# Result buffers, token numbers and tile order in the experts stage of a two-layer block

### What does this kernel compute?

```python
def _L1_ffn_ref(x, w_up, w_down, b_up, b_down, w_router):
    TOP_K = 2
    logits = jnp.einsum('bsd,ed->bse', x, w_router)
    top_vals, top_idx = jax.lax.top_k(logits, TOP_K)
    router_weights = jax.nn.softmax(top_vals, axis=-1)
    up = jnp.einsum('eud,bsd->bseu', w_up, x) + b_up
    h = jax.nn.gelu(up, approximate=False)
    down = jnp.einsum('edu,bseu->bsed', w_down, h) + b_down
    sel = jnp.take_along_axis(down, top_idx[..., None], axis=2)
    return jnp.einsum('bskd,bsk->bsd', sel, router_weights)
...
x = x + _L0_xattn_ref(...)
x = x + _L0_ffn_ref(...)
x = x + _L1_xattn_ref(...)
x = x + _L1_ffn_ref(_layernorm(x, axis=-1), ...)
```

### What was edited?

It acts on the experts stage and on what feeds it:

- `d_y` has four buffers in place of two, each with a semaphore of its own.
- VectorE no longer copies gates and token numbers two tiles ahead. The gates are read from `d_xt`, and the token numbers are copied just before `d_y` is written, once the adds of the tile four before have landed.
- The buffer of `d_xt` is loaded again only after `d_y` was written from it.
- GpSimd waits, before a tile's adds, for those of the tile two before it, and reads one value of the table in place of two: for the first tile of an expert, and for the first filling tile, it stands for the adds of the tile just before; for others it asks for nothing.
- Up to eight filling tiles have dummy rows of their own, behind the output, and blocks of their own in `rows`, which are written at the start of the third stage. The table takes four more steps on VectorE.

```diff
@@ -39,7 +39,9 @@
 TILES = (2 * B * S + E * (TT - 1)) // TT // 2 * 2 + 2
 REGION = B * S + TT
 SPARE = E * REGION
-COLUMNS = 4
+SPARES = TILES - B * S * 2 // TT
+DEEP = 4
+COLUMNS = 3
 KMAX = B * S // TT
 WCOLS = 2 * FF + FC + D
 HIGH = 0xFFFFF000
...
             feed_forward0(nc, sem, X, xg, P, halves, epsilons, passed, weights, W, W1r)
         if "C" in phases:
-            rows = nc.dram_tensor("rows", (SPARE + TT, ROW), F32, kind="Internal").ap()
+            rows = nc.dram_tensor("rows", (SPARE + SPARES * TT, ROW), F32, kind="Internal").ap()
...
@@ -1024,29 +1030,34 @@
         do(v.tensor_tensor(cand[:], cand[:], first[:], ALU.add))
         do(v.tensor_tensor(cand[:], cand[:], begun[:], ALU.mult))
         do(v.tensor_reduce(entry[:, 1:2], cand[:], AX_X, ALU.add))
-        do(v.tensor_scalar(spare[:], past[:, E - 1:E], float(SPARE), None, ALU.mult))
+        do(v.tensor_scalar(spare[:], ends[:, E - 1:E], P("part"), -float(TT), ALU.subtract, ALU.mult))
+        do(v.tensor_scalar(spare[:], spare[:], float(SPARE), None, ALU.add))
+        do(v.tensor_tensor(spare[:], spare[:], past[:, E - 1:E], ALU.mult))
         do(v.tensor_tensor(entry[:, 1:2], entry[:, 1:2], spare[:], ALU.add))
         do(v.tensor_copy(entryi[:, 0:2], entry[:]))
 
         do(v.tensor_tensor(first_tile[:, 0:E], begins[:], begun[:], ALU.mult))
-        do(v.tensor_tensor(first_tile[:, E:E + 1], past[:, E - 1:E], P("part"), ALU.mult))
-        do(v.tensor_reduce(before[:, 1:2], first_tile[:], AX_X, ALU.add))
-        do(v.tensor_scalar(before[:, 0:1], before[:, 1:2], 1.0, None, ALU.add))
+        do(v.tensor_tensor(first_tile[:, E:E + 1], past[:, E - 1:E], ends[:, E - 1:E], ALU.mult))
+        do(v.tensor_reduce(before[:], first_tile[:], AX_X, ALU.add))
+        do(v.tensor_scalar(is_first[:], before[:], P("part"), None, ALU.is_equal))
+        do(v.tensor_scalar(before[:], P("part"), float(DEEP - 1), None, ALU.add))
         do(v.tensor_copy(beforei[:], before[:]))
 
-        do(v.tensor_scalar(beforei[:], beforei[:], 1, 5, ALU.logical_shift_right, ALU.logical_shift_left))
-        do(v.tensor_scalar(entryi[:, 2:4], beforei[:], 16, None, ALU.add))
+        do(v.tensor_scalar(beforei[:], beforei[:], 2, 5, ALU.logical_shift_right, ALU.logical_shift_left))
+        do(v.tensor_tensor(beforei[:], beforei[:], is_first[:], ALU.mult))
+        do(v.tensor_scalar(entryi[:, 2:3], beforei[:], 16, None, ALU.add))
+        return n[0]
 
     def pad(eng, experts):
 
         eng.wait_ge(t_step, 1)
         for e in experts:
             row = eng.value_load(filli[0:1, e:e + 1], min_val=e * REGION, max_val=e * REGION + B * S)
-            eng.dma_start(rows[bass.ds(row, TT)], padding).then_inc(padded, 16)
+            eng.dma_start(rows[bass.ds(row, TT)], padding[0:TT]).then_inc(padded, 16)
 
     def spread(sp):
 
-        sp.wait_ge(t_step, 27)
+        sp.wait_ge(t_step, STEPS)
         sp.dma_start(in_dram, entryi[:]).then_inc(table_out, 16)
         sp.wait_ge(table_out, 16)
         sp.dma_start(table[:], in_dram.rearrange("t c -> (t c)").unsqueeze(0)).then_inc(table_in, 16)
@@ -1175,7 +1186,7 @@
                 load(1, 1, None)
                 sp.dma_start(earlier[:], before).then_inc(consts_in, 16)
                 sp.dma_start(number[:], tokens).then_inc(consts_in, 16)
-                sp.dma_start(rows[SPARE:SPARE + TT], padding).then_inc(consts_in, 16)
+                sp.dma_start(rows[SPARE:SPARE + SPARES * TT], padding[TT:]).then_inc(consts_in, 16)
                 with sp.Fori(1, G // 2) as h:
                     load(2 * h, 0, h)
                     load(2 * h + 1, 1, h)
...
-        gates = [sb(f"d_gates{p}", [128, TB]) for p in range(4)]
-        y = [sb(f"d_y{p}", [128, TB, D]) for p in range(2)]
+        y = [sb(f"d_y{p}", [128, TB, D]) for p in range(DEEP)]
...
@@ -1635,11 +1645,13 @@
             def _(sp):
                 def load(q, t, k, first):
 
-                    row = sp.value_load(table[0:1, bass.ds(COLUMNS * t + 1, 1)], min_val=0, max_val=SPARE)
+                    row = sp.value_load(table[0:1, bass.ds(COLUMNS * t + 1, 1)], min_val=0,
+                                        max_val=SPARE + (SPARES - 1) * TT)
                     if not first:
                         hold(sp, rows_in[k], 16 * q, passed)
                         hold(sp, xT_done, t - 3, passed)
-                        hold(sp, ends_kept, 2 * (t - 3), passed)
+                        hold(sp, number_kept, t - 3, passed)
+                        hold(sp, y_done, TB * (t - 3), passed)
                     sp.dma_start(xt[k][:], rows[bass.ds(row, TT)].rearrange("(j p) c -> p j c", p=128)).then_inc(rows_in[k], 16)
 
                 for k in range(4):
@@ -1650,33 +1662,42 @@
 
             @block.gpsimd
             def _(pool):
-                for p in range(2):
-                    pool.dma_start(out[B * S + p * TT // 2:B * S + (p + 1) * TT // 2],
-                                   padding[p * TT // 2:(p + 1) * TT // 2, 0:D]).then_inc(added[p], 16)
+                for p in range(DEEP):
+                    at, end = p * TT // DEEP, (p + 1) * TT // DEEP
+                    pool.dma_start(out[B * S + at:B * S + end], padding[at:end, 0:D]).then_inc(added[p], 16)
+
+                def rounds_of(t, k, back):
+
+                    if type(t) is int:
+                        return (t - back) // DEEP + 1
+                    return loop[0] + (1 if k >= back else 0)
 
                 def step(t, k):
+                    hold(pool, number_kept, t + 1, passed)
                     hold(pool, y_done, TB * t + TB, passed)
-
-                    for p in range(2):
-                        earlier = pool.value_load(table[0:1, bass.ds(COLUMNS * t + 2 + p, 1)], min_val=16,
-                                                  max_val=16 * TB * TILES // 2 + 16)
-                        hold(pool, added[p], earlier, passed)
+                    if later(t, 2):
+                        hold(pool, added[(k - 2) % DEEP], 16 * TB * rounds_of(t, k, 2) + 16, passed)
+                    before = pool.value_load(table[0:1, bass.ds(COLUMNS * t + 2, 1)], min_val=16,
+                                             max_val=16 * TB * TILES // DEEP + 16)
+                    hold(pool, added[(k - 1) % DEEP], before, passed)
                     for j in range(TB):
                         nc.gpsimd.indirect_dma_start(
                             out, bass.IndirectOffsetOnAxis(ap=numbers[k][:, j:j + 1].bitcast(U32), axis=0),
-                            y[k % 2][:, j, :], None, compute_op=ALU.add).then_inc(added[k % 2], 16)
-                over_tiles(pool, step)
-                for p in range(2):
-                    pool.wait_ge(added[p], 16 * TB * TILES // 2 + 16)
+                            y[k][:, j, :], None, compute_op=ALU.add).then_inc(added[k], 16)
+                loop = [None]
+                for t in range(4):
+                    step(t, t)
+                with pool.Fori(1, TILES // 4 - 1) as q:
+                    loop[0] = q
+                    for k in range(4):
+                        step(4 * q + k, k)
+                for k in range(4):
+                    step(TILES - 4 + k, k)
+                for p in range(DEEP):
+                    pool.wait_ge(added[p], 16 * TB * TILES // DEEP + 16)
 
             @block.vector
             def _(dve):
-                def keep_ends(k, loaded):
-
-                    dve.wait_ge(rows_in[k], loaded)
-                    nc.vector.tensor_copy(gates[k][:], xt[k][:, :, D]).then_inc(ends_kept, 1)
-                    nc.vector.tensor_copy(numbers[k][:], xt[k][:, :, D + 1].bitcast(I32)).then_inc(ends_kept, 1)
-
                 def keep_weights(t, k):
 
                     expert = dve.value_load(table[0:1, bass.ds(COLUMNS * t, 1)], min_val=0, max_val=E - 1)
@@ -1687,29 +1708,24 @@
                 def step(t, k):
                     dve.wait_ge(down_done, t + 1)
                     dve.wait_ge(w_kept, t + 1)
+                    dve.wait_ge(rows_in[k], 16 * (loop[0] if type(t) is not int else t // 4) + 16)
                     if later(t, 1):
                         dve.wait_ge(y_done, TB * t)
                     nc.vector.tensor_tensor(yb[:], psY[k % 2][:, 0:TT].rearrange("p (j d) -> p j d", d=D),
                                             w[k][:, WCOLS - D:].unsqueeze(1).to_broadcast([128, TB, D]),
                                             ALU.add).then_inc(yb_done, 1)
                     dve.wait_ge(yb_done, t + 1)
-                    if later(t, 2):
-                        dve.wait_ge(added[k % 2], 16 * TB * ((t - k) // 2 + k // 2) + 16 if type(t) is int else
-                                    16 * TB * (2 * loop[0] + k // 2) + 16)
+                    if later(t, DEEP):
+                        dve.wait_ge(added[k], 16 * TB * ((t - k) // DEEP if type(t) is int else loop[0]) + 16)
+                    nc.vector.tensor_copy(numbers[k][:], xt[k][:, :, D + 1].bitcast(I32)).then_inc(number_kept, 1)
```

(29 more changed lines are left out.)

### What does the profiler show before the change?

The page is one execution under the profiler, slowest core; times in us unless marked ns, Lnnn a source line. Parts: engine busy times, 40 slices in busy tenths (PEclk is TensorE's granted clock), DMA queues, the critical chain, the costliest instruction groups (busy, mean ns, idle before and its releaser), DMA issues. The chain is left out here.

```text
span 1140.1 us, 24544 instructions
## 1 busy us (share of the span) xinstructions
PE 965.9 (85%) x6530; PEld 848.2 (74%) x6530; DVE 735.8 (65%) x2486; ACT 571.7 (50%) x1116; POOL 678.2 (59%) x587
## 2 busy tenths in 40 slices
PE   3999999999999995999788888840989988899890
PEld 2889899998999884999366565630879878788780
DVE  5998988988888985774577676753334434344330
ACT  2666666666666653555245454520545544454450
POOL 5555666555556634442227777775477777777664
PEclk8999999999999997999568777855999999999995
DMA  3111111111111004000112222223345544445432
GB/s 118 31 37 30 29 35 42 35 29 29 35 29 29 15 10 167 1 0 1 30 31 80 72 72 74 86 64 94 51 56 66 64 62 56 58 63 63 58 42 18
DMA packets 73303, 55.97 MB, mean 49 GB/s; under 512 B 8321, under 2 KB 67713, under 8 KB 73122
## 3 DMA queue, kind: packets, MB, share of 16 engines
q0 software_dynamic: 24896, 18.11, 12.2%
q1 hardware_dynamic: 48242, 36.90, 11.9%
q10 hardware_dynamic: 128, 0.53, 0.2%
HBM read 26.64 MB, written 23.48 MB: 44 GB/s over the span
## 5 line engine op out<-in xcount | busy, mean ns | idle before, releaser
L1665 POOL DMA_INDIRECT out<-d_y,d_numbers x144 | 231.9, 1610 | 108.4 <-issue 82.9
L1734 ACT ACTIVATE d_hT<-d_psU,d_w 128x256 f32<-128x256 f32 x288 | 130.7, 474 | 108.1 <-PE d_psU L1774 103.9
L1774 PE MATMUL d_psU<-d_xT,d_w 128*128 128x256 f32 x576 | 156.0, 395 | 30.8 <-DVE d_w L1685 27.5
L305 POOL TENSOR_TENSOR a_kbd<-a_kparts,par 128x616 fp32r<-128x616 f32 x128 | 159.7, 1282 | 29.8 <-DVE a_kparts L386 29.8
L1783 PEld LDWEIGHTS d_psY<-d_w,d_hT 128*128 128x128 f32 x1152 | 152.9, 194 | 7.7
L682 PE MATMUL a_psO<-a_vx,a_probsT 128*128 128x72 f32 x1280 | 157.7, 270 | 0.0
L1197 POOL DMA_INDIRECT rows<-c_drow,c_slot x128 | 124.2, 971 | 53.1 <-issue 40.9
L1783 PE MATMUL d_psY<-d_w,d_hT 128*128 128x128 f32 x1152 | 153.3, 277 | 0.0
L682 PEld LDWEIGHTS a_psO<-a_vx,a_probsT 128*128 128x128 f32 x1280 | 152.8, 192 | 0.0
L1774 PEld LDWEIGHTS d_psU<-d_xT,d_w 128*128 128x128 f32 x576 | 100.8, 195 | 46.0 <-issue 35.4
L557 ACT COPY a_probsT<-a_psT 128x640 f32<-128x640 f32 x128 | 88.6, 692 | 70.8 <-PE a_psT L667 70.1
(11 more groups left out here) (201 smaller groups left out, 1757.7 us busy)
## 6 DMA issues: line engine op xcount, KB each, us to landing
d_xt<-rows SPq DMA_DIRECT2D x72, 130.0 KB, 2.4
W<-weights SPq DMA_DIRECT2D x8, 578.0 KB, 7.6
X<-x_in SPq DMA_DIRECT2D x16, 256.0 KB, 2.9
a_qT<-a_qT SPq DMA_DIRECT2D x32, 128.0 KB, 2.2
out<-X SPq DMA_DIRECT2D x16, 256.0 KB
a_ctx<-ctxT SPq DMA_DIRECT2D x16, 154.0 KB, 2.7
a_kT<-a_kT SPq DMA_DIRECT2D x32, 77.0 KB, 2.0
c_ctx<-ctxT SPq DMA_DIRECT2D x16, 154.0 KB, 2.5
```

Source lines behind the costliest of these rows:

```text
L305: nc.gpsimd.tensor_tensor(kbd[p][:, b, a, :].rearrange("p (h k) -> p h k", h=HH), kparts[:, a, b, :].unsqueeze(1).to_broadcast([128, HH, K ...
L1665: nc.gpsimd.indirect_dma_start(out, bass.IndirectOffsetOnAxis(ap=numbers[k][:, j:j + 1].bitcast(U32), axis=0), y[k % 2][:, j, :], None, co ...
L1734: nc.scalar.activation(hT[k % 2][:, c, :], psU[c][:, 0:TT], ACT.Gelu, bias=w[k][:, 2 * FF + c:2 * FF + c + 1]).then_inc(gelu_done, 1)
L1774: mm(psU[c][:, 0:TT], w[(k + ahead) % 4][:, c * 128:(c + 1) * 128], xT[(k + ahead) % 2][:], start=True, stop=True).then_inc(up_done, 1)
```

### What were the times without the change?

| What | Before |
| --- | --- |
| Median time (3 runs) | 1144.82 us (1137.21 to 1147.76) |
| Time of the profiled execution | 1141.88 us |
| Its span | 1140.1 us |
| TensorE matmul busy over the span | 965.9 us (85%) |
| VectorE busy over the span | 735.8 us (65%) |
| ScalarE busy over the span | 571.7 us (50%) |
| GpSimd busy over the span | 678.2 us (59%) |
| TensorE busy from 800 to 1100 us | 269.7 us of 300 us |
| GpSimd busy from 800 to 1100 us | 213.2 us of 300 us |

### What did the forecast say?

A loop of waits, with no engine full, was taken to bound the experts stage. About 18 us from full tiles and 11 us from filling tiles, less at most 2 us of cost, gave about minus 28 us: 1117 us, range 1101 to 1135.

### Did it help?

New time over old: 0.9751, so faster.

The changed kernel takes 1115.63 us (median of 4 runs, 1112.19 to 1120.14) against 1145.71 us before: a ratio of 0.9751, with a 95% interval of 0.9714 to 0.9788. The span of the profiled execution fell from 1140.1 to 1110.4 us, by 29.7 us.

What follows compares the result with a forecast made beforehand.

Steps and rivals of the forecast that it cites:

- The loop of waits set the pace before: Experts stage: no engine is full; a loop from landed adds to the adds two tiles later sets 4.0 us per tile.
- With four buffers `d_y` lies ready before the landing: Experts stage: four buffers take VectorE's two multiplications and one GpSimd table read out of the loop of waits.
- About 18 us in the full tiles: Experts stage: some 66 full tiles gain 0.2 to 0.35 us each, about 18 us, at an expected 3.8 us per tile.
- About 11 us in the filling tiles: End of experts stage: with own rows, five filling tiles follow at 3.7 us, not 6.0 us, giving about 11 us.
- At most 2 us for the longer table and the late copy: Four more table steps and the late copy of token numbers cost 2 us at most.
- two floors: Full tiles: TensorE's up step repeats after 3.73 us; two indirect DMAs at 1.55 us with 0.30 us gaps take 3.7 us.
- the waits at experts' starts for unchanged: Full tiles: the waits at the first tile of each expert remain.
- Late loads of `d_xt`: Strongest way to slower: loads late for TensorE by 0.6 us per tile lose 43 us over 72 tiles, ending near 1160 us.

### Why was the prediction right, and which of its reasons was not needed?

The prediction was 1117 us, and 1115.63 us was measured. Its sum had 18 us from the full tiles, 11 us from the filling tiles (the empty tiles at the end of the stage, which add into dummy rows), and at most 2 us of cost. The sum was right in both its parts. For the larger part it named the four buffers, and one table read beside them; either of the two alone brings most of that part, and the read alone is enough.

**The loop of waits set the pace before: right.** The loop runs from the landing of a tile's adds over VectorE's write of `d_y` and GpSimd's table reads to the adds of the tile two later. The chain of waits of the kernel before, through one turn of it, is this (start, duration, what; POOLq is GpSimd's sequencer):

```profile
1034.88 3.34 DMA out<-d_y,d_numbers
...
1038.32 0.13 DVE d_y L1700
...
1038.82 0.02 issue
...
1039.01 0.29 POOLq L1661
...
1039.73 0.28 POOLq L1661
...
1040.31 0.74 issue
1041.06 0.28 POOL out L1665
1041.34 1.58 issue
1042.91 3.29 DMA out<-d_y,d_numbers
```

A turn serves two tiles and takes 8.03 us (1034.88 to 1042.91): 3.34 us until the adds have landed, 0.60 us until `d_y` is written, 1.49 us for two table reads with their waits, 0.75 us until the first DMA starts, 1.85 us until the second one does. That is 4.0 us per tile, as the prediction had it. One read with its wait takes 0.72 us of it (1039.01 to 1039.73).

**"With four buffers `d_y` lies ready before the landing" as what frees the loop: enough for most of the gain, but not needed.** The main cause of the gain is that the loop came below the pace at which GpSimd can issue the adds, and either cut does that. Outside the waits at the seven experts' starts (the first tile of an expert waits for the adds of the tile just before it), a full tile took, in one profiled execution of each kernel:

| Kernel | us per full tile | waits at experts' starts, us | Time, us |
| --- | --- | --- | --- |
| Kernel before | 4.09 | 22.6 | 1146.36 |
| Two buffers, two reads (late copy and own dummy rows kept) | 4.09 | 22.3 | 1137.70 |
| Four buffers, two reads | 3.90 | 22.4 | 1124.46 |
| Two buffers, one read | 3.89 | 17.9 | 1115.48 |
| Four buffers, one read (the changed kernel) | 3.83 | 18.7 | 1115.63 |

In the steady tiles the two cuts are worth nearly the same, 0.19 and 0.21 us per tile, and together 0.26 us and not 0.40. By the medians the buffers alone gave 13.2 us, the read alone 22.2 us, and both together no more than the read. The read alone gains more, for one thing because it also shortens the waits at experts' starts, by 4.4 us, where it stands behind the landing. The full tiles account for 5.6 us of the 9.0 us between those two kernels (278.26 against 283.87 us); the rest stays open.

Why the second cut finds little: without one read, and with the late copy of token numbers in it (0.17 us), the turn shown comes to an estimated 8.03 - 0.72 + 0.17 = 7.5 us for two tiles. In the kernel with two buffers and one read GpSimd doesn't issue two tiles' adds that fast: in a quiet stretch its tiles start 3.87 us apart, 7.74 us for two, with gaps of 0.30 us only, and over its whole stage 127 of 144 gaps are 0.30 or 0.31 us, against 81 with both cuts put back. Over all full tiles the loop had lain 0.42 us per two tiles above that pace (8.19 against 7.77 us, twice the means of the table). Part of what the gaps gave was lost again: the indirect DMAs themselves took 234.3 us in that kernel against 228.9 us with both cuts put back.

**About 18 us in the full tiles: right, 21.6 us in the trace.** Outside the waits at experts' starts a tile took (275.32 - 18.74) / 67 = 3.83 us, where 3.8 had been forecast from two floors, TensorE's 3.73 us and GpSimd's 3.7 us; before it was (296.91 - 22.57) / 67 = 4.09 us. So the tiles themselves gave 17.8 us, as forecast. The prediction held the waits at experts' starts for unchanged; that step was wrong. They shrank by 3.8 us, since the read stands behind each of those landings; with the read put back they were 22.42 us again.

**About 11 us in the filling tiles, from dummy rows of their own: right.** Their stretch went from 28.63 to 18.34 us. With shared dummy rows put back it was 26.77 us, so 8.4 us come from the own rows; by the medians that kernel was 4.2 us slower, with intervals too wide to tell 4 from 8.

**At most 2 us for the longer table and the late copy: right.** VectorE's table steps took 7.2 us in place of 6.1 (777.13 to 784.30 against 774.40 to 780.47), but from the first step to the first add 34.2 us passed in place of 35.4. With the late copy in it and both cuts put back, the full tiles took as long as before (296.45 against 296.91 us).

**Late loads of `d_xt`, whose buffer is now loaded again only after `d_y` is written, as the way to a slower kernel: did not come.** TensorE was busy for all 50.00 us of each of the two stretches from 850 to 950 us, and its only wait for `d_xt` in the stage was that for the first tile, 22.6 us against 23.1 before.

### What carries over to other kernels?

Where a loop of waits runs beside an engine that is nearly full, write down both periods. Here two tiles took 8.19 us on average by the loop, and 7.77 us once the issuing engine was full, so that a cut at either place brought most of those 0.4 us, and the second cut little. The cheaper cut was a register load in the issuing engine's sequencer, which no busy time shows; it also counted at every place where the engine reads only after a landing, where four buffers alone changed nothing (22.4 us of such waits against 22.3). Whoever makes two such cuts at once has to put each back alone to learn what each is worth.

### What did the runs show of the hardware?

An indirect DMA's busy time on GpSimd is not the time of its transfer. This is the DMA that opens the turn shown above (kernel before, timeline of GpSimd):

```profile
1034.88 1.55 POOL L1665 DMA_INDIRECT out<-d_y,d_numbers  x1 [0.30 <-issue]
```

The instruction takes 1.55 us, and the adds are known to have landed 3.34 us after its start. The Trainium skill, page "Perfetto Trace Analysis", section "DMA Instruction — SWDGE (GPSIMD)", says that the profiler's end of such an instruction is the moment when the descriptors have been generated and not when the data have moved; the trace agrees, with 1.8 us between the two.

That same instruction is longer where VectorE copies expert weights during its end. Two cases from the changed kernel, the first from the stretch in which TensorE has no gap (850 to 950 us) and the second from the later one (timeline of all engines):

```profile
929.45 1.55 POOL L1684 DMA_INDIRECT out<-d_y,d_numbers  x1 [0.30 <-issue]
929.78 0.76 DVE L1706 COPY d_w<-W 128x1156 f32 x1 [0.50 <-issue]
...
1026.27 1.88 POOL L1684 DMA_INDIRECT out<-d_y,d_numbers  x1 [0.30 <-DMA out<-d_y,d_numbers]
...
1027.31 0.76 DVE L1706 COPY d_w<-W 128x1156 f32 x1 [0.53 <-issue]
```

The copy that ends 1.09 us after the DMA's start leaves it at 1.55 us; with the one that begins 1.04 us after it, the DMA takes 1.88 us. Over the stage of the kernel with two buffers and one read, 56 DMAs whose copy ran past 1.45 us from their start took 1.74 us on average (1.71 to 2.00), 12 with an earlier copy 1.56 us and 76 without one 1.56 us; in the changed kernel the three groups took 1.79 us (28), 1.57 us (40) and 1.56 us (76). So after the change the later part of the stage runs at 4.0 us per tile and not at 3.7 (nine tiles from 1008.65 to 1044.53 us, first DMA to first DMA): VectorE waits there for a buffer of `d_y`, and its copy falls on the end of each tile's second DMA. The Trainium skill, page "Advanced Engine Details and Errata", section "VectorE Performance Modes", says that the second SBUF port of VectorE is shared with GpSimd and that the two block each other where VectorE uses both of its ports. The trace agrees in part: a copy during the end goes with the 0.18 to 0.33 us above, while the one at 929.78 us runs within a DMA and lengthens nothing. No trace here shows which ports the copy uses, and no run moved it, so that the port as the reason, and what moving the copy would be worth, stay open.
